# Four attention layers around a state recurrence on eight cores: one fixed-point iteration fewer, length masks added after the score products, a feed-forward in quarter-width steps, new engine orders, and 231 instead of 85 filler products

**Profiler page.** The page is one execution under the profiler, slowest core; times in us unless marked ns, Lnnn a source line. Parts: engine busy times, 40 slices in busy tenths (PEclk is TensorE's granted clock), DMA queues, the critical chain, the costliest instruction groups (busy, mean ns, idle before and its releaser), DMA issues.

```text
span 199.5 us, 5330 instructions; the slowest of 8 cores (197.7 to 199.5 us)
## 1 busy us (share of the span) xinstructions
PE 175.0 (88%) x1902; PEld 122.7 (62%) x1902; DVE 146.9 (74%) x644; ACT 143.2 (72%) x517; POOL 17.1 (9%) x44
## 2 busy tenths in 40 slices
PE   7889998889789989999989987889799999979980
PEld 3456665457467756676756755458389767646750
DVE  0387897779997997898978978988450589669622
ACT  2259996069999998998889932589279779339830
POOL 8100111000111011000000123101100000100011
PEclk9999999999999999999999999999999999999997
DMA  5899989999400000000000000000000000000000
GB/s 97 244 341 230 301 274 315 345 348 352 146 0 5 0 5 0 0 3 3 0 3 3 0 3 0 2 3 0 0 5 0 0 3 0 5 0 0 3 0 25
DMA packets 3486, 15.29 MB, mean 77 GB/s; under 512 B 640, under 2 KB 2176, under 8 KB 2560
## 3 DMA queue, kind: packets, MB, share of 16 engines
q1 hardware_dynamic: 3456, 14.90, 24.3%
HBM read 14.83 MB, written 0.07 MB: 75 GB/s over the span
## 4 chain that ended last, share of the span: by engine, by line
PE 49%; ACT 21%; DVE 16%; issue 8%; DMA 2%; POOL 2%; SPq 0%; POOLq 0%; DVEq 0%
ACT probs L1312 14%; PE turned L1003 12%; PE scores L984 10%; PE mixed L1023 7%; PE chain_ps L1046 6%; ACT probs_t L1324 4%; DVE probs L1409 4%; PE scores L1046 3%; DMA w_l<-in_early 2%; PE scores L1195 2%; PE turned L1197 2%; PE scores L969 2%; POOL rstd L918 2%; DVE probs_t L1421 1%; DVE stats L1436 1%
## 5 line engine op out<-in xcount | busy, mean ns | idle before, releaser
L1312 ACT ACTIVATE probs<-probs,minus_max 128x256 f32<-128x256 f32 (+1 forms) x176 | 85.5, 491 | 17.4 <-DVE minus_max L1409 17.3
L1003 PE MATMUL turned<-ident_in,probs 128*128 128x128 f32 x336 | 49.4, 280 | 3.6 <-ACT probs L1312 1.0
L1003 PEld LDWEIGHTS turned<-ident_in,probs 128*128 128x128 f32 x336 | 36.4, 141 | 14.9 <-issue 4.4
L1312 ACT ACTIVATION_READ_ACCUMULATOR probs<-probs,minus_max 128x1 f32 x176 | 33.8, 192 | 0.0
L1324 ACT ACTIVATE probs_t<-turned 128x512 f32<-128x512 f32 (+1 forms) x52 | 28.5, 563 | 2.6 <-PE turned L1003 2.5
L1409 DVE CUSTOM_DVE_ANT_0 probs<-scores,bias 128x256 f32<-128x256 f32 x64 | 23.2, 420 | 4.0 <-PE scores L984 3.8
L918 POOL TENSOR_TENSOR rstd<-moments,minus_half 128x1 f32<-128x1 f32 x21 | 11.6, 550 | 162.4 <-DVE moments L1440 162.4
L1421 DVE COPY probs_t<-turned 128x512 f32<-128x512 f32 (+1 forms) x36 | 23.6, 669 | 1.6 <-PE turned L1003 1.5
L928 PE MATMUL turned<-filler 128*128 128x384 bf16 x88 | 21.1, 350 | 1.2 <-POOL filler L892 1.2
L1409 DVE CUSTOM_DVE_ANT_0 probs<-scores,zeros 128x256 f32<-128x256 f32 x48 | 17.5, 417 | 1.7 <-PE scores L984 1.7
L1409 DVE DVE_READ_ACCUMULATOR2_ANT minus_max<- 128x1 f32 x176 | 14.4, 82 | 0.0
(11 more groups left out here) (235 smaller groups left out, 268.3 us busy)
## 6 DMA issues: line engine op xcount, KB each, us to landing
bias<-in_bias SPq DMA_DIRECT2D x4, 2048.0 KB, 30.0
w_l<-in_w_l SPq DMA_DIRECT2D x2, 1024.0 KB, 14.0
rows<-in_rows SPq DMA_DIRECT2D x1, 1728.0 KB, 15.3
rows<-in_rows SPq DMA_DIRECT2D x1, 448.0 KB, 6.5
w_l<-in_w_l SPq DMA_DIRECT2D x1, 384.0 KB, 15.8
w_l<-in_early SPq DMA_DIRECT2D x1, 320.0 KB, 5.1
w_l<-in_early SPq DMA_DIRECT2D x1, 192.0 KB, 4.7
w<-in_w SPq DMA_DIRECT2D x1, 192.0 KB, 15.6
```

What stands on the lines that cost most here:

```text
L1003: last = pe.transpose(turned[:, half, q * S + c * P:q * S + (c + 1) * P], probs[gi % 2][:, 2 * half + q, c * P:(c + 1) * P], ident[:, :])
L1312: last = act.activation(out, out, ACT.Exp, bias=minus_max_of(a, s, m, slice(pos, pos + 1)), scale=-1.0, accum_out=sums[s][:, head(a, m, po ...
```

**Timings so far.**

| | before |
|---|---|
| time, median of 3 runs (lowest to highest) | 201.18 us (200.92 to 201.24) |
| the profiled execution: its own time / its span on the slowest core | 201.25 us / 199.5 us |
| span of the eight cores | 197.7 to 199.5 us |
| mean granted TensorE clock of the eight cores | 0.993 to 1.0 |
| TensorE busy | 175.0 us (88% of the span), 1902 products |
| VectorE busy | 146.9 us (74%) |
| ScalarE busy | 143.2 us (72%) |
| chain that ended last, by engine | PE 49%, ACT 21%, DVE 16%, issue 8%, DMA 2%, POOL 2% |
| filler products outside the recurrence, by the digits | 85 |

**Reference program.**

```python
# layer 0 attention; the other layers are softmax attention with 16 (layer 2: 8) heads
energy = jnp.einsum('bhsk,bhtk->bhst', Q, K)
lengths = jnp.sum(energy[:, :, 0, :] != 0, axis=-1)
energy = jnp.where(cols[None, None, None, :] >= lengths[:, :, None, None], -jnp.inf, energy)
score = jax.nn.softmax(energy / jnp.sqrt(dk), axis=-1)
out = jnp.einsum('bhst,bhtk->bhsk', score, V)
# layer 2: h[t] = silu(A h[t-1]) + u[t] over the 256 tokens, with u from the attention
# layer 3, feed-forward: layer_norm(x + gelu(x @ W1 + bf1) @ W2 + bf2)
```

**Modification.**

- ITERATIONS goes from 14 to 13 and SCAN_FILLER from 224 to 176 columns.
- In layer 0 the length mask is a product added to the scores. It is now added after the query-key products instead of before them, and TensorE waits for the length step only then. The length step itself counts the nonzero energies in one VectorE instruction instead of two.
- In layer 1's self attention the target mask is written to the first two score banks by a piece of its own ("mask", letter a in TensorE's order), which may run as soon as those two banks are read.
- The first feed-forward product of layer 3 is cut in four steps of one 128-column chunk instead of two steps of two chunks, and the second product waits chunk by chunk.
- The orders of the three engines and the split of the copies out of PSUM are others, and the filler digits sum to 231 (181 and 50) instead of 85 (64 and 21).

```diff
@@ -25,13 +25,13 @@
 NS = 64
 FF = 512
 FC = FF // P
-ITERATIONS = 14
+ITERATIONS = 13
 STRETCHES = [(0, 86), (86, 171), (171, 256)]
 REDO = 5
 ROW_TILE = 32
 FILLER = 384
 FIRST_FILLERS = 8
-SCAN_FILLER = 224
+SCAN_FILLER = 176
 SCORES_BANK_COST = 0.3
 SPREAD = 32
 MASKED = -1e30
@@ -138,7 +138,7 @@
         return ["normalize l3s", "out_projection l3s", "apply out_projection l3s", "turn X1 XT",
                 "project q l3c"]
     return ["normalize l3c", "out_projection l3c", "apply out_projection l3c", "turn X2 ZT",
-            "ff1 0 l3c", "ff1 1 l3c", "ff2 l3c", "apply ff2 l3c"]
+            "ff1 0 l3c", "ff1 1 l3c", "ff1 2 l3c", "ff1 3 l3c", "ff2 l3c", "apply ff2 l3c"]
 def beside(a, s):
@@ -209,7 +209,12 @@
         self.k = count["step"]
         self.on_pe = self.what in ON_PE
-        self.after = self.k - (2 if self.what == "ff2" or name.startswith("ff1 1") else 1)
+        self.chunks = FC // 4 if name.endswith("l3c") else FC // 2
+        self.after = self.k - 1
+        if self.what == "ff1":
+            self.after -= int(self.args[0])
+        if self.what == "ff2":
+            self.after -= FC // self.chunks - 1
         if self.on_pe:
             count["product"] += 1
         self.product = count["product"]
@@ -326,7 +331,7 @@
         return t
-STREAMS = {"scores": "s", "turn": "t", "values": "v", "exp": "e", "max": "m"}
+STREAMS = {"mask": "a", "scores": "s", "turn": "t", "values": "v", "exp": "e", "max": "m"}
 def stream(piece):
@@ -455,6 +460,8 @@
     def tensor_pieces(self):
         for kind, n, m in self.order:
+            if kind == "scores" and self.jobs[n][0].masked:
+                yield "mask", n, m
             if kind in ("scores", "turn", "values") or kind == "step" and n.on_pe:
                 yield kind, n, m
@@ -614,10 +621,12 @@
             self.pop(lane, queue)
-    def operands(self, n, which):
+    def operands(self, n, which, of_lengths=None):
         out = {}
         for need in operand_steps(*self.jobs[n])[which]:
+            if of_lengths is not None and need[0].startswith("lengths") != of_lengths:
+                continue
             if need in self.done:
                 out[need[1]] = max(out.get(need[1], 0), self.done[need].k)
         return out
@@ -636,32 +645,32 @@
 PAIRS3 = "111111111111111111111111"
 EARLY3 = "111111111111111111111111"
 KEPT1 = "ADAAADDADDAADAAADADADDADADADDDDADDDD"
-COPIES1 = "CACAADDABDAAAAAAAABACCBCDDCCCDCADDBA"
+COPIES1 = "BBDAAABAABADAAAACADABCDDCCDDDDCAACBA"
 KEPT3 = "DDDADDDA"
-COPIES3 = "CDBCBCBC"
+COPIES3 = "DCBCBCBC"
 TENSOR_ORDER1 = (
-    "0010111s0t1s0t0v0st0vt0vv0t10st0v0t1vvt1v010011010s01tstvv1tst0v0v0ts0t00v1v1010ts1t0vv01ts10t11vt1v"
-    "1ts01vvt1s0t0vvts1t1vvtstvv1tsvtts0tvvt0vt1vv10000111100s1t1s0tvvt0t1vv1001101")
+    "1001011s01t0s0tv0vts0tv0v0t10st0v0tv1tv1v010011010s01tstv1tvst0v0v0ts0t0v01v1010ts1t0vv01ts10t11vvt1"
+    "1ts01vvtst1vva0t0st1va1vtstva1tstvavts0tvvt0vt1vv10000111100s1t1s0tvvt0t1vv1001101")
...
 TENSOR_ORDER3 = (
-    "01010s1ssts0t1vt1vt0vv01100ss1ststvtvt0vv00000")
+    "01010ss1tss0t1vt1vt0vv01100ss1ststvtvt0vv0000000")
...
 FILLERS1 = (
-    "0500016004100000000000000030000000001000000000000000242000500300000000000000000000000000000000000000"
-    "0000000000000000000000000000000000000000000000000000000000000000000000000000010000000200260002000000"
-    "000000010041152")
+    "0052046014310000001000001033010000002000100100000021463021144300050100000000004000000000510120000000"
+    "2000110000000000100300004000000000000000000000000000102000000000000000000001001001040313063446610300"
+    "0030100010011443462")
 FILLERS3 = (
-    "0000030000000000000000000010031200300000000000000061010")
+    "011103000200001000000001001143330130000001100010016302006")
 PLAN1 = Plan([(L0S, 0), (L0S, 1), (L0C, 0), (L0C, 1), (L1C, 0), (L1C, 1), (L1S, 0), (L1S, 1), (L2A, 0), (L2A, 1)],
              FIRST1, [background(s) for s in range(TILES)], FILLS1, PAIRS1, EARLY1, KEPT1, COPIES1, FILLERS1,
              TENSOR_ORDER1, SCALAR_ORDER1, VECTOR_ORDER1)
@@ -940,13 +949,33 @@
                 elif fresh(sig["product_read"], st.early):
                     pe.wait_ge(sig["product_read"], st.early)
+            def mask_bank(s, bank):
+                pe.matmul(scores[:, bank, :].rearrange("p (v k) -> p v k", v=2), ident16[:, :],
+                          target[:, s, :].unsqueeze(1).to_broadcast([P, 2, S]), start=True, stop=False,
+                          skip_group_check=True)
+
+            def core_mask(n, m):
+
+                s = plan.lanes[n]
+                gi = plan.base[n] + m
+                steps_done({s: plan.done["load_mask", s].k})
+                if gi >= 2 and fresh(sig["max_ready"], 4 * (gi - 1)):
+
+                    pe.wait_ge(sig["max_ready"], 4 * (gi - 1))
+                for st in plan.freed[gi]:
+
+                    if st.bank in scores_banks(0):
+                        product_taken(st)
+                for bank in scores_banks(0):
+                    mask_bank(s, bank)
+
             def core_scores(n, m):
                 a, s = plan.jobs[n]
                 gi = plan.base[n] + m
                 placed = plan.done.get((f"project q {a.name}", 1 if a is L3S else 0)) if a.layer == "l3" else None
                 if m == 0:
-                    operands = plan.operands(n, 0)
+                    operands = plan.operands(n, 0, of_lengths=False)
                     if placed is not None:
                         operands[placed.lane] = placed.after
@@ -954,8 +983,6 @@
                     steps_done(operands)
                 elif m == 2 and placed is not None:
                     steps_done({placed.lane: placed.k})
-                if gi == 0 and ph == 1:
-                    pe.wait_ge(consts_cast, 1)
                 if gi >= 2 and fresh(sig["max_ready"], 4 * (gi + plan.together - 2)):
                     pe.wait_ge(sig["max_ready"], 4 * (gi + plan.together - 2))
@@ -965,25 +992,31 @@
                 seen = a.seen(s)
                 masked = a.masked
                 if masked:
-                    for bank in range(LANES_BANK):
-                        pe.matmul(scores[:, bank, :].rearrange("p (v k) -> p v k", v=2), ident16[:, :],
-                                  target[:, s, :].unsqueeze(1).to_broadcast([P, 2, S]),
-                                  start=True, stop=False, skip_group_check=True)
+                    for bank in scores_banks(1):
+                        mask_bank(s, bank)
                 heads = [(2 * ((gi + w) % 2) + u, v, i, j) for w in range(plan.together) for u, v, i, j in a.group(m + w)]
                 heads.sort(key=lambda place: place[1])
-                if a.lengths is not None:
-                    for bank, v, i, j in heads:
-                        rows_of = slice(ROW_TILE * i, ROW_TILE * (i + 1))
-                        h = ROW_TILE * i + j
-                        pe.matmul(scores[:, bank, v * S:v * S + seen],
-                                  ident16[rows_of, h:h + 1].to_broadcast([ROW_TILE, P]),
-                                  length_mask[a.lengths][rows_of, 0:seen], start=(v == 0 and not masked), stop=False,
-                                  skip_group_check=True)
                 for bank, v, i, j in heads:
                     rows_of = slice(ROW_TILE * i, ROW_TILE * (i + 1))
                     last = pe.matmul(scores[:, bank, v * S:v * S + seen], queries[a, s][rows_of, j, :],
-                                     keys[a][rows_of, 0:seen], start=(v == 0 and not masked and a.lengths is None),
-                                     stop=True, skip_group_check=True)
+                                     keys[a][rows_of, 0:seen], start=(v == 0 and not masked),
+                                     stop=a.lengths is None, skip_group_check=True)
+                    if v == 1 and bank % 2 == 1 and a.lengths is None:
+                        last.then_inc(sig["scores_ready"], 1)
+                if a.lengths is None:
+                    return
+
+                if m == 0:
+                    steps_done(plan.operands(n, 0, of_lengths=True))
+                if gi == 0 and ph == 1:
+                    pe.wait_ge(consts_cast, 1)
+                for bank, v, i, j in heads:
+                    rows_of = slice(ROW_TILE * i, ROW_TILE * (i + 1))
+                    h = ROW_TILE * i + j
+                    last = pe.matmul(scores[:, bank, v * S:v * S + seen],
+                                     ident16[rows_of, h:h + 1].to_broadcast([ROW_TILE, P]),
+                                     length_mask[a.lengths][rows_of, 0:seen], start=False, stop=True,
+                                     skip_group_check=True)
                     if v == 1 and bank % 2 == 1:
                         last.then_inc(sig["scores_ready"], 1)
@@ -1087,13 +1120,13 @@
                 elif w == "l0_fc2":
                     last = product(0, P, hidden[:, s, 0, :], weight("l0", "fc2"))
                 elif w == "ff1":
-                    for q in range(2):
```

(33 more changed lines are left out.)

**Forecast.** No one engine was taken to bound the whole: TensorE was busy 88%, with 49% of the chain of waits. 201.2 - 1.6 - 0.7 - 0.6 + 1.0 = 198.3, put at 198.6 us for order losses; range 196.6 to 201.2 us.

**Outcome.** The edit saved 1.5% of the run time.

The changed kernel takes 198.25 us (median of 4 runs, 197.95 to 201.1) against 201.15 us before. The ratio is 0.9853 with a 95% interval of 0.9833 to 0.9872: faster by 1.5%, about 3.0 us. The time is that of the slowest core, and it moved less than the typical core. In the profiled executions the median of the eight spans went from 198.8 to 195.0 us, that of the slowest from 199.5 to 196.2 us.

What follows compares the result with a forecast made beforehand.

Steps and rivals of the forecast that it cites:

- Length masks: Layer 0's length steps: fused count and score products run during mask making save 2.1 us, 1.6 us after ScalarE takes some back.
- Recurrence: Recurrence passes: one pass fewer of 0.73 us saves 0.7 us; the shorter filler is hidden, as ScalarE and pass-to-pass dependence set pace.
- Target masks and four-step feed-forward: Layer 1's early target mask and layer 3's feed-forward in four steps: about 0.6 us saved together, an estimate.
- Added fillers: TensorE's waits: 146 more fillers, 23.8 us, mostly hidden; 1.0 us overshoot ahead of ready products, nothing won back from the clock.
- Losses in the new orders: New engine orders: an allowance for losses that moves the forecast from 198.3 to 198.6 us.

**Why the prediction was right, and which of its steps missed.**

The prediction was 198.6 us, faster, and 198.25 us was measured. The direction and the sum held, and several of its steps did not.

The main cause of the gain is three waits made shorter. Each was put back alone in the changed kernel, and the median of the eight cores' spans, 195.0 us against 198.7 us before the change, rose by 1.4 us with the length masks as before, by 1.0 us with the recurrence as before, and by 0.95 us with the target masks as before. Together that is 3.35 of the 3.7 us by which this median core got faster, if the three add up, which was not tested. The rest, in which the feed-forward in four steps, the new engine orders and the fillers have a share, was not taken apart. A part of it may lie ahead of the first length mask, which started at 9.75 us before (median of the cores) and at 9.15 us with the length masks put back; but that start also differs by 0.45 us, from 8.85 to 9.3 us, between three kernels that are the same up to there.

That the sum came so near owes something to luck. It forecast a gain of 2.6 us. The median core gained 3.7 us, as the recurrence and the target masks gave more and the fillers cost less than their terms, and the time, which goes by the slowest core, gained only 3.0 us by the ratio.

- **Length masks, forecast 1.6 us.** The step said that one fused instruction in place of the nonzero test and the length sum saves about 0.4 us at each of two places, and that TensorE's score products run while the mask is being made. The fusion saves 0.34 us, a reduction of 0.42 us against a read of 0.084 us. With both put back the kernel took 199.46 us, 1.1 us over the changed one by the ratios to before (0.9909 and 0.9853), and the median core 1.4 us more. TensorE's score products waited 1.3 us for the length step again, where they wait for it nowhere in the changed kernel. The mechanism was right and the size near.
- **Recurrence, forecast 0.7 us.** The step counted one pass of 0.73 us and called the shorter filler hidden, as ScalarE and the dependence from pass to pass set the pace. The pass was right and the filler missed. One pass fewer is 0.73 us, but the pace also went from 0.2425 to 0.230 us a stretch, and back to 0.2425 us when pass count and filler were restored. Over 39 stretches that is 0.5 us, so the recurrence gave 1.2 us. The reason given, that TensorE shows no idle time ahead of these fillers, decides nothing: the filler waits for no semaphore, and that idle time is 0.0 us in the kernel after as well. The sign stood in ScalarE's own row: its activations take 0.235 us and started 0.2425 us apart, so ScalarE was not what set the pace. After the change they start 0.230 us apart, with no gap. That TensorE's product with its filler, which shrank from 0.259 to 0.239 us, had set the pace is inferred, as filler and pass count were restored together.
- **Target masks and four-step feed-forward, forecast 0.6 us together.** This term was too small. The target masks alone gave 0.95 us on the median core and 0.5 us in the time by the ratios; the four steps were not tested. VectorE's largest wait for score products over layer 1 and the work up to layer 2's scores, summed on one core, went from 3.8 to 2.7 us, and to 3.9 us with the masks put back.
- **Added fillers, forecast as a cost of 1.0 us for 146 of them.** The term was too large by the best estimate. With all digits halved (86 fillers) the kernel took 197.86 us, with ratios to before of 0.9835 (0.9819 to 0.9852) against 0.9853 (0.9833 to 0.9872), so the 145 cost 0.4 us, with intervals that overlap and whose far ends lie 1.1 us apart. So most of them lie in real waits. The step also said that they win nothing back, as the granted clock was at 0.993 to 1.0 already. The time bears that out, but the clock is not safe with few: with 86 fillers three of eight cores of one execution had a mean clock of 0.987 to 0.991, and one of them was at 0.59 and 0.55 over 4 us and lost 1.2 us there. Over four executions each it was 4 of 32 cores below 0.993 against 1 of 32 with all fillers, which is too few to tell. With none the kernel took 214.07 us, and the clock stood at 0.50, the 1.2 GHz level, on the slowest core after layer norms in which TensorE had been busy 2.9 of 5 us. The Trainium skill, "TensorE: Matmul & The Clock Gate", section "Part 1: The HAM clock gate", says that the clock follows how busy the array has been recently; the trace agrees.
- **Losses in the new orders, forecast 0.3 us.** No single run isolates them. There was a loss of another kind: with the 231 fillers of the changed kernel TensorE stopped for 0.8 to 1.6 us on three of eight cores near 35 us, in the middle of six fillers that wait for nothing.

The median core gained 3.7 us and the time only 3.0 us. The stop explains a part at most: halving only the fillers ahead of it took it away on all cores, and the ratio to before went from 0.9853 to 0.9837, 0.3 us, with overlapping intervals. In that run the slowest core was one that had started its first score product at 11.1 us, where others had started at 9.0 to 10.0 us. What makes the starts of cores differ was not settled.

**What to carry to other kernels.**

In a loop of two engines that hand over to each other, a filler that waits for nothing shows no idle time ahead of it, whether it is in the pace or not. Compare the distance of the other engine's starts with what one of its instructions takes: 0.2425 against 0.235 us meant that something else set the pace, and a filler 48 columns shorter, together with one pass fewer, brought it to 0.230 us. Fillers in waits can cost little and still show large in the chain of waits (31 us here, about 0.4 us of cost for 145 of them), so judge fillers by taking some away, and look at the clock of every core, not of the slowest alone. Where a mask is added to scores in PSUM, add it last if it is ready late, so that the products that need no late operand run while it is made; add it first, in a wait of TensorE, if it is ready early.

**What the runs showed of the hardware.**

- TensorE's granted clock fell to 0.50, the 1.2 GHz level, in the kernel with no fillers outside the recurrence, after 5 us in which TensorE was busy 2.9 us, and it stayed there for 10 us of work at 3.8 and 4.4 of 5 us busy.
- Fillers of 384 columns follow each other by 0.16 us at the upper level: a row of four took 0.81 us and a row of two 0.49 us. The Trainium skill, "TensorE: Matmul & The Clock Gate", section "Back-to-back issue gap", gives columns / 2.4 plus 2.5 ns for the gap of a single product at the upper level, which makes an estimate of 162.5 ns; the trace agrees.
- TensorE can stop in a row of products that wait for no semaphore. All four kernels with all the early fillers had the stop, on 1 to 4 of 8 cores. At its longest it was 1.6 us in the changed kernel, 1.9 us with the target masks put back, 2.1 us with the length masks put back, and 0.5 us with the recurrence as before; each time it came after the second of the same six fillers. In the changed kernel, on core 4 with the stop, the second instruction packet of one queue was moved at 33 to 34 us, among loads that kept the DMA engines busy 98% of that stretch; on core 5 without it, at 28 to 29 us. Over the four kernels with all the early fillers the packet came at 32 to 36 us on the 11 cores with the stop and before 33 us on the 21 without. With the early fillers halved it came at 33 to 34 us on two cores, and there was no stop, so a late packet stops TensorE only together with the fillers. The kernels with fewer early fillers (before, all halved, none, early ones halved) had no stop on any of their 32 cores. That the late packet is what TensorE stood for is inferred from this and not shown by itself. The two packets in the traces (queues and their shares of the stretch), core 4 and then core 5:

```profile
q8 instruction: 1, 0.02, 6.7%
```

```profile
q8 instruction: 1, 0.02, 5.7%
```

- The Trainium skill, "Runtime: NRT & Kernel Launch", section "Instruction fetch mechanics", says that each engine's instructions come in blocks of 16 KiB over a DMA queue of their own and that this is mostly hidden. The packets of 0.02 MB fit that. If the late packet is what TensorE stood for, it was not hidden beside the loads here.
- An accumulated output of a VectorE tensor_scalar costs a read of 0.084 us after the 0.425 us of the instruction, against 0.42 us for a reduction of its own over 256 columns.
